# Attention matmuls in 64-row halves in a planned order, and finished blocks copied and transposed out of PSUM in one place

### Which function is being tuned?

```python
x = x + attention(layernorm(x))        # 2048 tokens, D = 1024, 16 heads of 64, causal, RoPE
x = x + moe_ffn(layernorm(x))          # one of 8 experts per sequence, hidden width 64
# attention:
qkv = einsum('bsd,ed->bse', x, W_qkv); q, k = rope(q), rope(k)
scores = where(causal, q @ k.T / sqrt(64), -inf)
out = softmax(scores) @ v
out = einsum('bsd,ed->bse', out, W_o)
# moe_ffn: h = relu(z @ W_down[idx] + b_down[idx]);  y = (h @ W_up[idx] + b_up[idx]) * gate
```

### What was edited?

All matmuls of the attention stage now use 64 rows. A projection and the matmuls with V are each cut into an upper and a lower row half that accumulate into the same bank; the two halves issued side by side go to two different banks, and a second pass swaps them after a wait for the first. A Python function plans, at build time, which scores, projection pieces, first and second halves each iteration issues. The outputs of a block have banks 4 and 5 alone, and Q and K (or the two halves of the up-projection) banks 6 and 7, evacuated together once both are complete. VectorE copies and transposes both heads of a finished block in one go, and the reciprocals and the last transpose follow together. The exp outputs have eight buffers, where there were six.

```diff
+def plan_attention(steps, npair, nqb, npt):
+    SLOT, EXP0, LATE, MASK = 512, 240, 900, 3300
+    COPY, REST, QKEV, YEV = 6600, 2900, 6700, 3300
+    MAXP, PVMAX, RDY, HOLD, SPAN = 4, 3, 100, 2, 234
...
+    slots = {"P": 16, "Y": 2}
...
+    while nxt < ns or prev or cur < len(items) or rest is not None:
...
+                pe = max(pe, exp_end[it - 2] + 200)
+            pe += width(it)
...
+            if it >= npt:
+                begin = max(begin, read[it - npt] + LATE)
...
+            while pos + k < lim and k < MAXP and (
+                    it >= ns or behind > k
+                    or (pe + SLOT * (k + 1) + tail <= until and behind - k > -AHEAD)):
+                k += 1
...
+            dve = max(dve, done[1] + LATE) + COPY
+            free = dve + 300
...
+    return items, firsts, proj, ends, border, rests
...
-    LAG = 4
-    NPT = 6
-    FILL = (3, 3, 2, 0, 0)
+    NPT = 8
...
+        def pv_first(s, i):
...
+            if j == 0 and I > 0:
+                e.wait_ge(s_pvev, 2 * group(s, i))
+            for k in range(2):
+                h = k ^ FLIP[i]
+                r = slice(64 * k, 64 * k + 64)
+                e.matmul(bank(4 + h)[:, sg:512],
+                         vsb[r, j * VW + p * 192 + 64 * h:j * VW + p * 192 + 64 * h + 128],
+                         PT[I % NPT][r, 512 * h + sg:512 * h + 512],
+                         start=(j == 0), stop=False,
+                         skip_group_check=True).then_inc(s_pvf, 1)
+
+        def pv_second(s, i, ready):
...
+            e.wait_ge(s_pvf, 2 * (s * NS + ready + 1))
+            for k in range(2):
+                h = k ^ FLIP[i] ^ 1
...
+        def proj_rows(s, n, r, lo, hi):
...
+            for x in range(lo, hi):
+                c, second = x % DC, x // DC
+                for k in range(2):
+                    w = k ^ second
+                    rr = slice(64 * k, 64 * k + 64)
+                    ins = e.matmul(bank(6 + w),
+                                   wqk[P % 2][rr, (w * DC + c) * 128:(w * DC + c + 1) * 128],
+                                   uT[rr, c * S + qb * 512:c * S + qb * 512 + 512],
...
+            for it in range(NIT):
...
+                if it < NS:
+                    scores(s, it)
+                if PROJ[it] is not None:
...
+                        proj_rows(s, n, r, lo, hi)
+                    elif q >= 0:
+                        up_rows(s, n, r, lo, hi)
+                if it > 0:
+                    for i in FIRSTS[it - 1]:
+                        pv_second(s, i, FIRSTS[it - 1][-1])
+                for i in FIRSTS[it]:
+                    pv_first(s, i)
...
+        def pv_copy(s, i):
+            I, G = s * NS + i, group(s, i)
+            e.wait_ge(s_pv, 2 * (I + 1))
...
+            e.tensor_copy(nrm[G % 2][0:64, :], bank(4)[0:64, :])
+            e.transpose(rb[G % 2][64:128, :], bank(4)[64:128, :]).then_inc(s_pvev, 1)
+            e.tensor_copy(nrm[G % 2][64:128, :], bank(5)[64:128, :])
+            e.transpose(rb[G % 2][0:64, :], bank(5)[0:64, :]).then_inc(s_pvev, 1)
```

More of the change, by code:

```diff
@@ L32, with width, diag, last @@
 SHUF16 = list(range(16, 32)) + list(range(16))
+def plan_attention(steps, npair, nqb, npt):
+    SLOT, EXP0, LATE, MASK = 512, 240, 900, 3300
+    COPY, REST, QKEV, YEV = 6600, 2900, 6700, 3300
+    MAXP, PVMAX, RDY, HOLD, SPAN = 4, 3, 100, 2, 234
+    LAGMAX, FORCE, AHEAD = 5, 3, 0
+    ns = len(steps)
+    def width(i):
+        return 512 - 128 * max(0, steps[i][2] - 4 * steps[i][1])
+    def diag(i):
+        return steps[i][2] >= 4 * steps[i][1]
+    def last(i):
+        return steps[i][2] == 4 * steps[i][1] + 3
+    items = []
+    for n, r in enumerate(range(nqb, npair * nqb)):
+        items.append(("P", r))
+        if n % 2 == 1:
+            items.append(("Y", n // 2))
+    items += [("Y", y) for y in range((npair - 1) * nqb // 2, 16)]
+    slots = {"P": 16, "Y": 2}
+    total = sum(slots[k] for k, _ in items)
+    work = [0]
+    for i in range(ns):
+        work.append(work[-1] + EXP0 + 4 * width(i))
+    pe = act = dve = free = ready = 0
+    exp_end, usable, read = {}, {}, {}
+    nxt = cur = pos = did = it = 0
+    prev, rest = [], None
+    firsts, proj, ends, border, rests = [], [], {}, {}, {}
+    while nxt < ns or prev or cur < len(items) or rest is not None:
+        until = 1e15
+        if it < ns:
+            if it >= 2:
+                pe = max(pe, exp_end[it - 2] + 200)
+            pe += width(it)
+            begin = max(act, pe + LATE)
+            if it >= npt:
+                begin = max(begin, read[it - npt] + LATE)
+            act = begin + EXP0 + 4 * width(it)
+            exp_end[it] = act
+            usable[it] = act + (MASK if diag(it) else 200)
+            until = act - width(min(it + 1, ns - 1)) - LATE
+        burst = ended = None
+        near = (HOLD and nxt < ns and not any(last(x) for x in prev)
+                and any(last(x) for x in range(nxt, min(nxt + HOLD, ns))))
+        if cur < len(items) and pe >= ready - RDY:
+            n = slots[items[cur][0]]
+            behind = int(work[min(it + 1, ns)] * total / (SPAN * 2370.0)) + 1 - did
+            lim = n // 2 if pos < n // 2 else n
+            if near and it < ns and lim == n:
+                lim -= 1
+            tail = sum(width(x) for x in prev)
+            k = 0
+            while pos + k < lim and k < MAXP and (
+                    it >= ns or behind > k
+                    or (pe + SLOT * (k + 1) + tail <= until and behind - k > -AHEAD)):
+                k += 1
+            if k:
+                burst = (cur, pos, pos + k)
+                pe += SLOT * k
+                did += k
+                pos += k
+                if pos == n:
+                    ended = (items[cur][0], pe)
+                    ends[it] = cur
+                    cur += 1
+                    pos = 0
+        done = None
+        for k in prev:
+            pe += width(k)
+            read[k] = pe
+            if last(k):
+                done = (k, pe)
+        rests[it] = []
+        if done:
+            if rest is not None:
+                dve += REST
+                rests[it].append((rest[0], True))
+            dve = max(dve, done[1] + LATE) + COPY
+            free = dve + 300
+            border[it] = done[0]
+            rest = (done[0], it)
+        if ended:
+            dve = max(dve, ended[1] + LATE) + (QKEV if ended[0] == "P" else YEV)
+            ready = dve + 300
+        elif rest is not None and rest[1] < it:
+            left = 99
+            if cur < len(items):
+                left = slots[items[cur][0]] - pos
+            if left >= 7 or it - rest[1] >= 6 or it >= ns or pe < ready:
+                dve = max(dve, pe) + REST
+                rests[it].append((rest[0], False))
+                rest = None
+        now = []
+        while nxt < ns and nxt < it and len(now) < PVMAX:
+            j = steps[nxt][2]
+            if (now and last(now[-1])) or (j == 0 and nxt and nxt - 1 not in read):
+                break
+            ok = max(usable[nxt], free if j == 0 else 0)
+            if it - nxt < npt - FORCE:
+                if ok > pe + RDY:
+                    break
+                if it - nxt < LAGMAX and it < ns and pe + 2 * width(nxt) > until:
+                    break
+            pe = max(pe, ok) + width(nxt)
+            now.append(nxt)
+            nxt += 1
+        firsts.append(now)
+        proj.append(burst)
+        prev = now
+        it += 1
+    return items, firsts, proj, ends, border, rests
@@ L45, in build_program @@
     NTIL = NPAIR * TPP
-    LAG = 4
-    NPT = 6
-    FILL = (3, 3, 2, 0, 0)
-    assert SPP >= 5 * TPP and NT == 16
+    NPT = 8
+    assert NT == 16 and NQB == 4
+    ITEMS, FIRSTS, PROJ, ENDS, BORDER, RESTS = plan_attention(STEPS, NPAIR, NQB, NPT)
+    NIT = len(FIRSTS)
+    PHASE = {}
+    for _f in FIRSTS:
+        if _f:
+            _o = (max(PHASE.values(), default=-1) + 1)
+            PHASE.update({_i: _o for _i in _f})
+    FLIP = {i: o % 2 for i, o in PHASE.items()}
+    NPROJ = [sum(k == "P" for k, _ in ITEMS[:n]) for n in range(len(ITEMS) + 1)]
+    NUP = [n - m for n, m in enumerate(NPROJ)]
+    ENDED_AT = {ITEMS[c]: it for it, c in ENDS.items()}
+    LAST_P = ENDED_AT[("P", NPAIR * NQB - 1)]
+    REST_AT = {i: it for it, v in RESTS.items() for i, _ in v}
     def diag(i):
@@ L103, in build_program @@
     ropeB = sb("ropeB_s", [128, S], F32)
+    xa_at = top[0]
     xa = [sb(f"xa{i}", [128, D], F32) for i in range(2)]
@@ L147, in build_program @@
     wdsel = at("wdsel", [128, DC * HE], BF16, Er + 8192)
-    PT = [at(f"PT{i}", [128, 1024], BF16, Fr + 2048 * i) for i in range(NPT)]
+    PT = [at(f"PT{i}", [128, 1024], BF16, Fr + 2048 * i) for i in range(6)]
+    PT += [at(f"PT{6 + i}", [128, 1024], BF16, xa_at + 2048 * i) for i in range(2)]
     nrm = [at(f"nrm{i}", [128, 512], F32, Fr + 12288 + 2048 * i) for i in range(2)]
@@ L183, in build_program @@
```

(142 more changed lines are left out.)

### Where does the old version spend its time?

The page is one execution under the profiler, slowest core; times in us unless marked ns, Lnnn a source line. Parts: engine busy times, 40 slices in busy tenths (PEclk is TensorE's granted clock), DMA queues, the critical chain, the costliest instruction groups (busy, mean ns, idle before and its releaser), DMA issues.

```text
span 2454.8 us, 41752 instructions; the slowest of 8 cores (2438.9 to 2454.8 us)
## 1 busy us (share of the span) xinstructions
PE 2115.5 (86%) x10491; PEld 791.7 (32%) x10696; DVE 1363.8 (56%) x2512; ACT 1371.0 (56%) x1755; POOL 1203.8 (49%) x1300
## 2 busy tenths in 40 slices
PE   4899999998888888889888888888988888888895
PEld 2433333244422222224432222222443222222242
DVE  4555555487445555549745545554964554544494
ACT  1267777854266666675326556666532665656751
POOL 0266666552355565545235555554524555555451
PEclk9999999999999999999999999999989998989996
DMA  7110000574012111167401111116740111111524
GB/s 182 44 19 10 10 15 5 129 223 147 26 38 58 44 44 44 45 160 243 138 27 52 44 44 44 54 42 161 239 150 18 44 44 44 44 48 48 138 70 146
DMA packets 52616, 191.62 MB, mean 78 GB/s; under 512 B 6446, under 2 KB 6574, under 8 KB 52146
## 3 DMA queue, kind: packets, MB, share of 16 engines
q1 hardware_dynamic: 42482, 153.27, 17.7%
q0 software_dynamic: 9920, 35.68, 8.9%
HBM read 163.75 MB, written 58.72 MB: 91 GB/s over the span
## 4 chain that ended last, share of the span: by engine, by line
PE 56%; DVE 24%; issue 11%; POOL 3%; DMA 2%; ACT 2%; DVEq 1%; another core or an unknown queue 1%; SPq 0%; ACTq 0%; POOLq 0%
PE ps L306 17%; PE ps L274 16%; PE ps L290 11%; PE ps L262 8%; DVE rb L622 3%; DVE nrm L621 3%; DVE qks L608 3%; DVE t1b L609 3%; DVE xr L730 2%; DVE xu L641 2%; POOL qks L837 2%; ACT PT L557 2%; DVE st6b L647 2%; DVE st6b L648 1%; PE ps L322 1%
## 5 line engine op out<-in xcount | busy, mean ns | idle before, releaser
L557 ACT ACTIVATE PT<-ps 128x1024 bf16<-128x1024 f32 (+3 forms) x1280 | 1108.4, 896 | 642.2 <-PE ps L290 582.4
L306 PE MATMUL ps<-PT,vsb 128*128 128x384 bf16 (+3 forms) x2489 | 696.8, 356 | 55.8 <-DVE rb L622 32.4
L274 PE MATMUL ps<-uT,wqkb 128*128 128x512 bf16 x1976 | 571.8, 393 | 103.8 <-DVE xr L730 69.5
L837 POOL TENSOR_TENSOR qks<-qks,ropeB_s 128x512 f32<-128x512 f32 x256 | 327.9, 1281 | 536.1 <-DVE t1b L609 533.3
L608 DVE LOAD_MASK_SELECT qks<-ps x256 | 3.2, 13 | 594.0 <-PE ps L274 507.5
L621 DVE COPY nrm<-ps 64x512 f32<-64x512 f32 x256 | 174.4, 681 | 234.7 <-PE ps L306 232.7
L274 PEld LDWEIGHTS ps<-uT,wqkb 128*128 128x128 bf16 x2048 | 191.3, 100 | 340.6 <-issue 179.8
L859 POOL TENSOR_TENSOR aT<-nrm,rb 128x512 bf16<-128x512 f32 x128 | 162.3, 1268 | 258.6 <-DVE rb L632 258.5
L306 PEld LDWEIGHTS ps<-PT,vsb 128*128 128x128 bf16 x2560 | 163.0, 97 | 319.3 <-issue 284.3
L290 PE MATMUL ps<-qk1q,qk1k 64*128 64x512 bf16 (+3 forms) x1280 | 231.6, 356 | 13.5 <-ACT PT L557 6.2
L262 PE MATMUL ps<-wvb,uT 128*128 128x512 bf16 x990 | 238.9, 394 | 3.3 <-issue 1.9
(11 more groups left out here) (95 smaller groups left out, 1668.6 us busy)
## 6 DMA issues: line engine op xcount, KB each, us to landing
xa<-x SPq DMA_DIRECT2D x64, 512.0 KB, 4.4
xu<-x SPq DMA_DIRECT2D x50, 512.0 KB, 10.3
xr<-x_d SPq DMA_DIRECT2D x48, 512.0 KB, 3.7
out<-xr SPq DMA_DIRECT2D x48, 512.0 KB, 2.6
x_d<-xu SPq DMA_DIRECT2D x42, 512.0 KB, 4.7
wqkb<-wqk POOLq DMA_DIRECT2D x32, 512.0 KB, 5.5
wvb<-wv POOLq DMA_DIRECT2D x16, 512.0 KB, 16.7
wob<-wo POOLq DMA_DIRECT2D x16, 512.0 KB, 15.6
```

Source lines behind the costliest of these rows:

```text
L274: ins = e.matmul(bank(b), wqk[P % 2][:, (w * DC + c) * 128:(w * DC + c + 1) * 128], uT[:, c * S + qb * 512:c * S + qb * 512 + 512], start= ...
L306: e.matmul(bank(4 + x % 3)[:, sg:512], vsb[:, j * VW + p * 192 + 64 * h:j * VW + p * 192 + 64 * h + 128], PT[I % NPT][:, 512 * h + sg:512 ...
L557: e.activation(dst, src, AF.Exp, bias=-CSHIFT, scale=0.125).then_inc(s_exp, 1)
L837: e.tensor_mul(qks[m % 2][:, :], qks[m % 2][:, :], ropeB[:, qb * 512:qb * 512 + 512]).then_inc(s_rmul, 1)
```

### What were the times without the change?

| what | before |
|---|---|
| profiled execution | 2454.8 us, its span 2454.8 us (cores: 2438.9 to 2454.8) |
| median of three runs | 2665.9 us |
| TensorE busy | 2115.5 us, 86% |
| ScalarE busy | 1371.0 us, 56% |
| VectorE busy | 1363.8 us, 56% |
| GpSimd busy | 1203.8 us, 49% |
| granted TensorE clock, mean of the core | 0.958 |

### Faster or slower?

The kernel now needs 3.4% less time.

The kernel became faster, by much less than forecast: 2372.0 us median against 2455.6 us, a ratio of 0.9658 with a 95% interval of 0.964 to 0.9675. Two of the three runs behind the 2665.9 us given before were over 200 us longer than the third; such runs, which show a lower granted clock on four of the eight cores (0.80 to 0.83 in the two of the changed kernel), are left out of the ratios, and no other median here moves by more than 2.6 us with them, save that of the last experiment, where they are left out of the times too. The profiled execution took 2369.5 us, its slowest core 2368.0 us.

What follows compares the result with a forecast made beforehand. Floor: ScalarE's 1108.4 us of exps, with TensorE's slots as long (1120 us). Removing 269 us of row-count switches and 100 us of other waits gave 2454.8 - 369, about 2085 us; range 1980 to 2250 us.

Steps and rivals of the forecast that it cites:

- the forecast's sum: Whole kernel: 269 us of row-count changes and 100 us of other waits go, 2454.8 - 369, about 2085 us.
- Every matmul a 64-row pair: 1280 steps by 0.21 us, 269 us saved: Attention stages: with all matmuls as 64-row pairs, columns stay the same and switches to 128 rows vanish, saving 269 us.
- 0.65 us were forecast: Attention step of one score pair and two matmuls with V: three slots of 0.216 us, against 0.86 us before.
- bad case: Block copies uncovered, 357 us; second halves waiting 0.1 us a step, 128 us: near 2570 us; over 2% slower: 0.05.
- The planned order removes another 100 us of waits: Attention stages: planned order removes part of the other waits, among them projections on the single bank 7, 100 us.
- Eight exp buffers should cover most of the 2.8 us per block: Block ends: copying and transposing both heads blocks the next block's matmuls with V 2.8 us; eight exp buffers mostly cover it.
- 213 us left: ScalarE's waiting behind scores in the attention stages: 582.4 less 369 leaves 213 us.

Runs made afterwards that it cites:

- the last experiment: Changed kernel with banks given back after 64 of 512 columns and without GpSimd's causal mask and the wait for it: 2228.2 and 2229.8 us.

### Why was the forecast right in its sign and wrong in its size?

**What happened, in one paragraph.** The kernel gained 84 us where 370 us were forecast. The 269 us that were to go with the changes between 64-row and 128-row matmuls did go, or nearly: those changes cost TensorE some 250 us in the kernel before and nothing after. But the change put new standstills in their place that the forecast's sum had at nothing. Second halves wait for first halves: with that wait taken away the kernel took 2330.9 us, 41 us less. The outputs of a block go through one pair of banks, TensorE takes its instructions in order, and it stood 142.9 us at first matmuls of new blocks until VectorE had emptied the pair (32.4 us with three rotating banks before). When VectorE gave the banks back after 64 of 512 columns, with its work kept, the kernel took 2278.6 us, 93 us less: the holding of the banks alone cost more than the whole change gained. And TensorE ran longer at half its clock. So the halves as such brought little: with matmuls of all 128 rows put back into the planned order the kernel took 2395.9 us, and 60 of the 84 us belong to the rest of the change.

**"Every matmul a 64-row pair: 1280 steps by 0.21 us, 269 us saved".** This step failed, not in the 0.21 us but in what stood against it. A step with whole rows in the new order still takes 0.87 us from scores (L409) to scores, with the matmuls with V (L425) between them; the lines give start and length in us:

```profile
305.94 0.39 PE L409 MATMUL ps<-qk1q,qk1k 64*128 64x512 bf16 x2
306.27 0.61 PE L425 MATMUL ps<-PT,vsb 128*128 128x512 bf16 x2
306.81 0.39 PE L409 MATMUL ps<-qk1q,qk1k 64*128 64x512 bf16 x2
```

The same step with halves, in the changed kernel, where 0.65 us were forecast, takes 0.77 us, with 0.34 us instead of 0.22 us from the scores to the second halves with V (L441; L427 are first halves):

```profile
263.69 0.40 PE L409 MATMUL ps<-qk0q,qk0k 64*128 64x512 bf16 x2
264.03 0.39 PE L441 MATMUL ps<-PT,vsb 64*128 64x512 bf16 x2
264.25 0.39 PE L427 MATMUL ps<-PT,vsb 64*128 64x512 bf16 x2
264.46 0.40 PE L409 MATMUL ps<-qk0q,qk0k 64*128 64x512 bf16 x2
```

The pairs do run side by side where nothing holds them: eight halves, four slots of 512 columns, go by in 0.86 us, as fast as four whole matmuls (L471 are projections).

```profile
306.31 1.04 PE L471 MATMUL ps<-uT,wqkb 64*128 64x512 bf16 x8
307.17 0.40 PE L409 MATMUL ps<-qk1q,qk1k 64*128 64x512 bf16 x2
```

The Trainium skill says so too (TensorE: Matmul & The Clock Gate, Part 3, The mechanism: matmuls in different row groups overlap), and the trace agrees.

The table adds this up from the starts of the matmuls in the four attention stages, as the median of the eight cores. A delay is the distance to the next start less the matmul's own slot (0.216 us per 512 columns, a pair of halves counted once); short is under 0.2 us, and only full clock is counted. Half clock is a granted clock of 0.50.

| us | before | new order, whole rows | changed kernel | changed, banks back early |
|---|---|---|---|---|
| delays at changes of the row count | 251 | 204 | 0 | 0 |
| all short delays, these included | 275 | 217 | 125 | 130 |
| time at half clock | 97 | 123 | 166 | 72 |

So 251 us went, close to the forecast, but 125 us of short delays stand where 24 us of others had stood. With the wait of second halves taken away they are 42 us, so that wait is some 83 us of them; longer delays took about half of this back there. The forecast had 0.1 us a step for it, 128 us, only in its bad case and nothing in its sum. The Trainium skill gives a reason for that wait (PSUM — Partial Sum Buffer, "PSUM bank collisions raise a hardware error": different row tiles may not access one bank at the same time, and software has to see to it); no run here tried two row halves on one bank without it. Longer delays did not fall at all: 217 us before, 220 us in the changed kernel, 265 us without that wait. Against whole rows in the new order the halves save 92 us of short delays and the kernel gains 24 us of it: the bank wait is 142.9 us with halves and 76.1 us without, and the time at half clock is 43 us longer. Why the bank wait doubles with halves was not tested by itself; that a block's last matmuls come a pass later is the likely reason.

**"The planned order removes another 100 us of waits".** Of the right kind, and too large: 60 us with whole rows. This gain lies in the three sequences that carry an up-projection, which became 25 to 33 us shorter, while the first, which has none, went from 376 to 399 us. The waits on the one bank that projections and up-projection shared (69.5 and 52.6 us) left the trace, and the changes of the row count became fewer (204 instead of 251 us); the bank pair of the outputs and the clock took part of this back. No run took order, banks and buffers apart.

**"Eight exp buffers should cover most of the 2.8 us per block".** This step failed too; it put the wait for the one pair of banks at nothing. The emptying took what was forecast (682, 720, 660 and 710 ns in the block shown, 2.7 us from first to last), but the buffers do not help when the waiting matmul stands in front of the scores in TensorE's order. The forecast named this loss only as its bad case, at 357 us; the banks' holding cost 93 us.

**The clock came with it.** In the changed kernel the granted TensorE clock of the slowest core is 0.942, against 0.958 before. The windows around one wait of 2.04 us at the end of a block, from 277.2 to 279.3 us (stretch and length in us; busy time and count of TensorE, weight loads, VectorE, ScalarE, GpSimd; granted clock, DMA share, GB/s):

```profile
270.00:276.00 6.00, 5.92 (x58) 3.01 (x54) 2.54 (x6) 3.60 (x6) 4.02 (x8) 1.00 0.15 13
276.00:281.00 5.00, 2.73 (x24) 1.31 (x22) 3.90 (x7) 3.28 (x4) 4.93 (x7) 1.00 0.47 93
281.00:284.40 3.40, 3.40 (x22) 1.77 (x21) 2.37 (x4) 2.11 (x3) 0.84 (x2) 0.50 0.00 0
284.40:290.00 5.60, 5.60 (x54) 2.77 (x50) 3.51 (x10) 3.18 (x5) 3.73 (x6) 1.00 0.00 0
```

TensorE was busy 2.73 of 5 us, and the 3.4 us that followed ran at 0.50, the 1.2 GHz level; then 2.4 GHz came back. With the banks given back early the time at half clock in the attention stages fell from 166 to 72 us, and the cores' clock was 0.958 to 0.968. So some of the 93 us is clock: as an estimate, what runs in 94 us at clock 0.50 takes 47 us at 1.00, so at most about half.

**What is behind the banks.** With the banks given back early the wait for GpSimd's mask more than doubled (34.4 to 73.9 us), and with the second halves' wait gone as well it was 91.7 us; that kernel took 2268.8 us, only 10 us below the early banks alone, so those two savings did not add. Leaving out the mask, and with it GpSimd's work on it, saved 49 us in either case: 2322.7 us with the banks held, where the bank wait was still 150.9 us, and 2228 to 2230 us with the banks back early. So this saving did add, and the longer wait for the mask does not explain why the early banks brought no more than 93 us: without any mask they brought the same. Even in the last of these kernels, where 56.1 us of the wait for VectorE were left or had come back, ScalarE idled 365.8 us behind scores; the forecast had 213 us left. Why the rest of it remains is open: ScalarE has some 275 us of exps and TensorE some 280 us of slots (1296 by 0.216 us) in stages that still took 343 to 371 us there, and no run separated what couples them.

### What carries over to other kernels?

A cost that a change removes is a gain only after what the change puts in its place is priced too, and in the sum, not in the bad case; put the old form back inside the new order to learn what the new form itself brings. Before giving a rotating buffer up for a simpler pair, look at what stands behind the waiting instruction on an in-order engine: if it is the work that feeds another engine, deeper buffers elsewhere do not hide the wait. Where a workload has a stretch without one of its parts, as the first sequence here without an up-projection, compare that stretch by itself: here it became 19 us longer although 63 us of changes had left it, which showed that what came in their place cost more in attention alone.

### What did the runs show of the hardware that was not expected?

Two row halves, where nothing held them, cost the same 0.216 us per 512 columns as one whole matmul, though they take two instructions and two weight loads for one (15144 weight loads in the record after, 10696 in the one before); the cost measured here lay in waits. A change between 64-row and 128-row matmuls cost about 0.1 us in either direction, in the old order and in the new. A wait of 2 us on TensorE was followed by 3.4 us at half the clock in the windows above, so that bank wait cost more than its own length. The copies that VectorE made from SBUF in the run with early banks (448 columns, f32) have means of 709 and 685 ns, near the 682 ns of 512 columns from PSUM, but the means hide two kinds: the 94 of 256 that ran while GpSimd was idle took 341 to 353 ns, and among those that overlapped with it some took up to 2529 ns, where the copies from PSUM in the changed kernel took 658 to 684 ns throughout.
